# A two-layer graph kernel on one core: landings told by two, slots freed by four, and 544 chunks of pass three gathered early

**Profile.** The page is one execution under the profiler, slowest core; times in us unless marked ns, Lnnn a source line. Parts: engine busy times, 40 slices in busy tenths (PEclk is TensorE's granted clock), DMA queues, the critical chain, the costliest instruction groups (busy, mean ns, idle before and its releaser), DMA issues. The chain is left out here.

```text
span 12028.4 us, 144995 instructions
## 1 busy us (share of the span) xinstructions
PE 8069.4 (67%) x23193; PEld 5461.5 (45%) x23193; DVE 7491.8 (62%) x27417; ACT 1039.1 (9%) x2758; POOL 9000.3 (75%) x9507
## 2 busy tenths in 40 slices
PE   3666666666666666666666666679777766666765
PEld 2444444444444444444444444444556444444543
DVE  6666667667666666666665554444777555555656
ACT  1011111111111111111100000014000000000001
POOL 7777777777777777777777777766777777777776
PEclk8555555555555555555555555569555555555555
DMA  4222222222222222222222222249322222222222
GB/s 129 53 53 53 53 53 53 53 53 53 53 53 53 74 53 53 53 53 53 53 53 53 53 53 58 53 164 364 92 71 71 55 53 53 53 53 53 53 53 66
DMA packets 493316, 824.60 MB, mean 69 GB/s; under 512 B 159644, under 2 KB 325272, under 8 KB 479912
## 3 DMA queue, kind: packets, MB, share of 16 engines
q0 software_dynamic: 303136, 621.43, 20.2%
q10 hardware_dynamic: 51534, 121.58, 2.7%
q1 hardware_dynamic: 137786, 72.31, 2.1%
HBM read 663.57 MB, written 151.10 MB: 68 GB/s over the span
## 5 line engine op out<-in xcount | busy, mean ns | idle before, releaser
L730 PE MATMUL bank<-rings,O 128*128 x20496 | 7413.9, 482 | 3708.4 <-SPq L491 3195.5
L730 PEld LDWEIGHTS bank<-rings,O 128*128 128x128 f32 x20496 | 4990.8, 309 | 6110.7 <-issue 6074.9
L579 POOL DMA_INDIRECT rings<-gather_table,walk x6250 | 5907.1, 945 | 1915.6 <-issue 1869.6
L1362 DVE TENSOR_TENSOR base<-base,bank 128x128 f32 x6444 | 1859.7, 289 | 2846.4 <-PE bank L730 2766.2
L607 POOL DMA_INDIRECT rings<-typed_rows,base x2877 | 2719.0, 945 | 923.0 <-issue 847.2
L1486 DVE TENSOR_TENSOR base<-base,bank 128x129 f32 x3804 | 1102.9, 290 | 1400.1 <-PE bank L730 1335.7
L1354 DVE TENSOR_SCALAR O<-iota_f,walk 128x128 f32<-128x128 f32 x6444 | 1869.1, 290 | 0.4
L1439 DVE TENSOR_SCALAR O<-iota_f,tabs 128x128 f32<-128x128 f32 x3804 | 1359.2, 358 | 1.2
L874 ACT COPY bank<-base 128x256 f32<-128x256 f32 (+1 forms) x921 | 333.5, 362 | 4769.3 <-DVE base L1220 4171.2
L1220 DVE COPY_PREDICATED base<-bank,held 128x256 f32<-128x256 int32 (+1 forms) x921 | 459.8, 499 | 0.0
L1217 DVE COPY_PREDICATED base<-bank,base 128x256 f32<-128x256 int32 (+1 forms) x921 | 459.6, 499 | 0.0
(11 more groups left out here) (187 smaller groups left out, 1736.5 us busy)
## 6 DMA issues: line engine op xcount, KB each, us to landing
rings<-gather_table,walk POOLq DMA_INDIRECT x6250, 2.5
typed_rows<-work ACTq DMA_DIRECT2D x66, 1024.0 KB, 7.6
rings<-typed_rows,base POOLq DMA_INDIRECT x3125, 2.5
typed_rows<-base ACTq DMA_DIRECT2D x32, 1024.0 KB, 7.8
early_rows<-rings SPq DMA_DIRECT2D x31, 512.0 KB, 11.4
rings<-early_rows SPq DMA_DIRECT2D x248, 64.0 KB
gather_table<-work SPq DMA_DIRECT2D x15, 448.0 KB, 4.3
residual<-work SPq DMA_DIRECT2D x14, 448.0 KB, 3.4
```

Of the source, the lines that this page charges most:

```text
L579: pool.indirect_dma_start(ring3[:, n % SLOTS, 0:D], None, tabs_d[p], rows_at(src_t[:, n:n + 1])) \
L730: pe.matmul(to[:, 0:width], O[:, o, :], rings[:, bass.ds(slot * HW, width)], start=True, stop=True).then_inc(step_summed[p], 1)
L1362: dve.tensor_tensor(y, y, of[:, 0:D], ALU.add).wait_op(step_summed[p], s + 1, "sem-ge") \
```

**Starting point.**

| what | before |
|---|---|
| time, median of 3 runs | 12030.24 us (12028.07 to 12031.36) |
| the profiled execution, its own time | 12030.22 us |
| its span | 12028.4 us |
| GpSimd (POOL) busy | 9000.3 us (75%) |
| TensorE (PE) busy | 8069.4 us (67%) |
| VectorE (DVE) busy | 7491.8 us (62%) |
| ScalarE (ACT) busy | 1039.1 us (9%) |

**Task.**

```python
# layer 0: two rounds of normalised neighbour sums
for _ in range(2):
    msgs = x[row] * norm[:, None]
    x = segment_sum(msgs, col, num_segments=n)
    out = out + x
# layer 1: one sum over typed rows, then a layer norm and a self product
W = einsum('tb,bio->tio', alpha, weight)             # 16 types
h_all = einsum('ni,tio->tno', x, W)
msgs = h_all[edge_type, col] * norm_w[:, None]
h = segment_sum(msgs, row, num_segments=n)
```

**Patch.** Three things change.

- Two neighbouring slots share one landing semaphore, and the relay tells TensorE of two chunks at once (`PAIR`).
- The relay tells GpSimd of free slots by four instead of by two (`FREED`).
- `EARLY` grows from 248 chunks (every fourth of 35 to 1023) to 544 (every third of 36 to 1665). It now reaches into the fourth piece, so its gathers wait for more typed blocks in turn.

```diff
+    PAIR, FREED = 2, 4
...
-    EARLY = list(range(SLOTS + 3, 2 * GC, 4))
+    EARLY = list(range(SLOTS + 4, SLOTS + 4 + 3 * 544, 3))
...
-        rows_gathered = several("rows_gathered", SLOTS)
+        rows_gathered = several("rows_gathered", SLOTS // PAIR)
...
                 for n in range(CHUNKS + BEHIND):
-                    if n < CHUNKS:
-                        if n in landing_of[p]:
-                            sp.wait_ge(rows_gathered[n % SLOTS], landing_of[p][n])
-                        else:
-                            r = early_at[n]
-                            sp.wait_ge(x_or_early_loaded[r % XS], x_total[r % XS] + 16 * (r // XS + 1))
-                        sp.sem_inc(landed[p], 1)
-                    if p == 2 and n + FETCH_LEAD in early_at:
-                        r, slot = early_at[n + FETCH_LEAD], (n + FETCH_LEAD) % SLOTS
-                        sp.dma_start(ring3[:, slot, 0:D], early_d[r * P:(r + 1) * P, :]) \
-                            .then_inc(x_or_early_loaded[r % XS], 16)
+                    if n < CHUNKS and (n % PAIR == PAIR - 1 or n == CHUNKS - 1):
+                        pair = range(n // PAIR * PAIR, n + 1)
+                        for q in pair:
+                            if q not in landing_of[p]:
+                                r = early_at[q]
+                                sp.wait_ge(x_or_early_loaded[r % XS], x_total[r % XS] + 16 * (r // XS + 1))
+                        direct = [landing_of[p][q] for q in pair if q in landing_of[p]]
+                        if direct:
+                            sp.wait_ge(rows_gathered[n % SLOTS // PAIR], direct[-1])
+                        sp.sem_inc(landed[p], len(pair))
+                    ahead = range(n + FETCH_LEAD + 1 - PAIR, n + FETCH_LEAD + 1) if p == 2 and n % PAIR == PAIR - 1 else ()
+                    for q in ahead:
+                        if q in early_at:
+                            r = early_at[q]
+                            sp.dma_start(ring3[:, q % SLOTS, 0:D], early_d[r * P:(r + 1) * P, :]) \
+                                .then_inc(x_or_early_loaded[r % XS], 16)
...
                     m = n - BEHIND
-                    if 0 <= m < CHUNKS - SLOTS and (m % 2 or m == CHUNKS - SLOTS - 1):
+                    if 0 <= m < CHUNKS - SLOTS and (m % FREED == FREED - 1 or m == CHUNKS - SLOTS - 1):
...
                         sp.wait_ge(step_summed[p], blk + (first_step(p, m) + 1))
-                        sp.sem_inc(slot_free[p], 1 + m % 2)
+                        sp.sem_inc(slot_free[p], m % FREED + 1)
...
                 sp.dma_start(early_d[k * BATCH * P:(k + 1) * BATCH * P, :].rearrange("(q p) f -> p q f", p=P),
                              ring3[:, h:h + BATCH, 0:D]).then_inc(early_stored[k % STAGES], 16)
...
             need = [pool.value_load(dst[(g + 1) * GC * P - 1:(g + 1) * GC * P].unsqueeze(0))
-                    .with_bounds(min_val=0, max_val=N - 1) for g in range(2)]
+                    .with_bounds(min_val=0, max_val=N - 1) for g in range(piece_of(EARLY[-1]) + 1)]
```

More of the change, by code:

```diff
@@ L399, in build @@
                     for k, g in enumerate(ORDER)}
-        filled, landing_of, staging_of = [0] * SLOTS, [{}, {}, {}], {}
+        filled, landing_of, staging_of = [0] * (SLOTS // PAIR), [{}, {}, {}], {}
         for p in range(3):
@@ L404, in build @@
                 for r in range(len(EARLY)):
-                    filled[r % SLOTS] += 16
-                    staging_of[r] = filled[r % SLOTS]
+                    filled[r % SLOTS // PAIR] += 16
+                    staging_of[r] = filled[r % SLOTS // PAIR]
             for n in range(CHUNKS):
                 if p < 2 or n not in early_at:
-                    filled[n % SLOTS] += 16
-                    landing_of[p][n] = filled[n % SLOTS]
+                    filled[n % SLOTS // PAIR] += 16
+                    landing_of[p][n] = filled[n % SLOTS // PAIR]
         def piece_of(n):
@@ L482, in relay @@
                     sp.sem_inc(landed[p], 16)
-                held_word = -1
                 for n in range(CHUNKS + BEHIND):
-                    if n < CHUNKS:
-                        if n in landing_of[p]:
-                            sp.wait_ge(rows_gathered[n % SLOTS], landing_of[p][n])
-                        else:
-                            r = early_at[n]
-                            sp.wait_ge(x_or_early_loaded[r % XS], x_total[r % XS] + 16 * (r // XS + 1))
-                        sp.sem_inc(landed[p], 1)
-                    if p == 2 and n + FETCH_LEAD in early_at:
-                        r, slot = early_at[n + FETCH_LEAD], (n + FETCH_LEAD) % SLOTS
-                        sp.dma_start(ring3[:, slot, 0:D], early_d[r * P:(r + 1) * P, :]) \
-                            .then_inc(x_or_early_loaded[r % XS], 16)
+                    if n < CHUNKS and (n % PAIR == PAIR - 1 or n == CHUNKS - 1):
[14 more added lines that the diff above has]
+                                .then_inc(x_or_early_loaded[r % XS], 16)
                     if p == 2 and n >= SLOTS and n % 8 == 0 and (n - SLOTS) // 8 < GROUPS:
@@ L499, in relay @@
                     m = n - BEHIND
-                    if 0 <= m < CHUNKS - SLOTS and (m % 2 or m == CHUNKS - SLOTS - 1):
+                    if 0 <= m < CHUNKS - SLOTS and (m % FREED == FREED - 1 or m == CHUNKS - SLOTS - 1):
                         at = column(p, m)
[L502 to L505, removed]
+                        word = sp.value_load(ends[p // 2][0:1, at // 4:at // 4 + 1]) \
+                            .with_bounds(min_val=0, max_val=(1 << 28) - 1)
                         blk = (word >> (7 * (at % 4))) % P if at % 4 else word % P
                         sp.wait_ge(step_summed[p], blk + (first_step(p, m) + 1))
-                        sp.sem_inc(slot_free[p], 1 + m % 2)
+                        sp.sem_inc(slot_free[p], m % FREED + 1)
             for p in range(2):
@@ L528, in _ @@
                 h = k % STAGES * BATCH
-                for r in range(k * BATCH, (k + 1) * BATCH):
-                    sp.wait_ge(rows_gathered[r % SLOTS], staging_of[r])
+                for r in range(k * BATCH + PAIR - 1, (k + 1) * BATCH, PAIR):
+                    sp.wait_ge(rows_gathered[r % SLOTS // PAIR], staging_of[r])
                 sp.dma_start(early_d[k * BATCH * P:(k + 1) * BATCH * P, :].rearrange("(q p) f -> p q f", p=P),
@@ L579, in _ @@
                     pool.indirect_dma_start(ring3[:, n % SLOTS, 0:D], None, tabs_d[p], rows_at(src_t[:, n:n + 1])) \
-                        .then_inc(rows_gathered[n % SLOTS], 16)
+                        .then_inc(rows_gathered[n % SLOTS // PAIR], 16)
             pool.wait_ge(step_summed[1], STEPS)
@@ L596, in _ @@
                                         rows_at(idx_s[:, column(2, n):column(2, n) + 1])) \
-                    .then_inc(rows_gathered[r % SLOTS], 16)
+                    .then_inc(rows_gathered[r % SLOTS // PAIR], 16)
             for n in range(CHUNKS):
```

**Estimate beforehand.** GpSimd was taken to bound all three passes at one gather per 1.25 us. From 12030 us, minus 46 for the closed hole, plus 2 for coarser messages, came 11,986 us, range 11,974 to 12,008.

**Effect.** The kernel needs nearly the same time, 0.27% less.

| | before | after |
|---|---|---|
| time, median of 9 runs | 12028.42 us (12023.76 to 12031.36) | 11994.13 us (11993.53 to 11998.00) |
| span of the profiled execution | 12028.4 us | 11991.7 us |

The ratio is 0.9973, with a 95% interval of 0.9964 to 0.9982: 34.3 us faster. Of the spans of the two profiled executions, it is 36.7 us.

What follows compares the result with a forecast made beforehand.

Steps and rivals of the forecast that it cites:

- 46.6 us hole: GpSimd, 32 slots filled, waits 46.6 us for the first freed one; closing it moves everything behind up about 46 us.
- 296 more gathers end the early stretch 370 us later, near 8,707 us: Ahead of pass three: 296 x 1.25 = 370 us more early gathers, so typed rows are complete and the hole closes.
- The rest keeps up at 0.70 us per step: Chunks 36 to 1665: GpSimd's two gathers per three chunks allow 0.70 us per step, against 0.78 before; GpSimd stays the limit.
- The witness: Stretch of the profile before: with a backlog, the chain ran 36 steps in 20 us, 0.56 us per step, under the old relay.
- the rival of a relay stuck at 0.94 us per chunk: Relay and fetches hold 1,630 chunks at 0.94 us, losing some 170 us: about 12,155 us; any slower outcome was given 0.10.
- PAIR and FREED do nothing in passes one and two: Passes one and two: fewer SyncE messages take nothing from GpSimd's pace of one gather per 1.25 us, so nothing is gained.
- 2 us for the coarser messages: Whole kernel: an allowance of 2 us lost to coarser SyncE messages, added to the forecast time.
- 945 ns for a fixed price: GpSimd in all three passes: each gather takes 0.945 us plus 0.30 us unexplained, one per 1.25 us as its own pace.

Runs made afterwards that it cites:

- the bitwise form of the waits: Kernel before with register waits written `& (P - 1)` in place of `% P`: 12034.96 us, ratio 1.0002 (0.9993 to 1.0011).

**Why the prediction was right, and where its gain was 10 us off.**

It held in direction and range: 11,986 us was forecast, with 11,974 to 12,008, and 11,994 us was measured, 8 us later than forecast. The forecast gain was 44 us; 34 came. (The kernel before, at 12,030 us in the forecast, has a median of 12,028 us over nine runs.)

**The main cause.** GpSimd issues a gather every 1.25 us through all three passes and sets the time. The change removes no gather; it fills one 46.6 us hole in which GpSimd waited for the first freed slot, because TensorE was still at the typed rows. The wait began at 8376.45 us, and TensorE's timeline of before shows its last matmuls of the typed stage end at 8413.95 and the first step of pass three begin at 8421.00:

```profile
8410.13 3.60 PE L785 MATMUL bank<-work,held 128*128 128x512 f32 x8
8413.57 0.38 PE L791 MATMUL bank<-base,held 128*128 128x128 f32 x2
8421.00 4.24 PE L730 MATMUL bank<-rings,O 128*128 x20 [7.05 <-SPq L491]
```

After the change the same wait is the usual 0.30 us. That the hole is the cause was shown by size: with the coarser messages in place (landings told by two, slots freed by four), 16 more early chunks shrank it from 46.65 to 25.3 us and the time fell by 19.6 us; 40 more shrank it to 1.5 us and the time fell by 42.2 us. Of the 296 chunks that the change moves, 40 do nearly all the work.

**Step by step.**

- *296 more gathers end the early stretch 370 us later, near 8,707 us, and the first free slot is told before it is wanted.* The last early gather began at 8707.23 us, and no gather of pass three waited for SyncE longer than 0.3 us.
- *The rest keeps up at 0.70 us per step.* It did, at 428 steps in 300 us. The witness was a stretch of the profile before in which a backlog had run at 0.56 us per step; its granted clock was 0.83, and that of pass three after 0.60 and 0.61, so it was not quite the case that it stood for. With the early chunks alone, under the old messages, 0.70 us was held as well, at 0.52 and 0.57, so the rival of a relay stuck at 0.94 us per chunk (12,155 us) was not near.
- *PAIR and FREED do nothing in passes one and two.* Busy and idle time of their gathers went from 7822.7 to 7825.1 us. With the coarser messages alone the hole stayed at 46.65 us and nothing was gained: 12052.2 us against 12043.2 for the kernel before on that chip.
- *2 us for the coarser messages, the only loss in the sum.* This is the term that was mis-sized. In the two profiled executions the hole gave 46.6 us and the span 36.7, so 9.9 us were lost. 6.9 us of them are longer gathers in pass three: busy time 2719.0 + 234.8 us before, 2446.5 + 514.2 after. Another 2.2 us lie ahead of the early stretch (first early gather at 8026.37 us before, 8028.52 after), less than the 7.6 us by which nine runs of the kernel before differ, and 0.5 behind the last gather (50.9 and 51.4 us from its start to the end of the span). The prediction took 945 ns for a fixed price, and a few gathers pay more. How much of the loss is the messages' own isn't settled: alone they took 9.0 us more than the kernel before, with 2.5 us, within its uncertainty, for the bitwise form of the waits; and the early chunks without them gained 39.0 us, which is 7.6 short of the hole too.

**Which gathers are longer.** The longest ones stand beside 14 additions of VectorE in pass three, which add a bias row to the node sums and read two SBUF tiles. The timeline after shows one (start, duration, engine, line):

```profile
9178.18 0.94 POOL L610 DMA_INDIRECT rings<-typed_rows,base  x1 [0.30 <-issue]
...
9178.95 1.08 DVE L1497 TENSOR_TENSOR walk<-walk,rows 128x896 f32<-128x896 f32 x1
9179.43 1.43 POOL L610 DMA_INDIRECT rings<-typed_rows,base  x1 [0.30 <-issue]
...
9181.16 0.94 POOL L610 DMA_INDIRECT rings<-typed_rows,base  x1 [0.30 <-issue]
```

The gather that began ahead of the addition took 0.94 us. The one that began within it took 1.43 and ended some 0.8 us after the addition did (9180.86 and 9180.03). The Trainium skill, page "SBUF — State Buffer", section "Who interferes with whom", says that a VectorE instruction with two SBUF inputs contends with a GpSimd instruction that reads SBUF (the gather reads its row numbers there), that the shared port pair is an exclusive lock, and that issue order decides who blocks. A gather begun first that keeps its 0.94 us, and one begun second that ends some 0.8 us after the addition, agree with that. The same section infers that such additions leave the making of DMA descriptors alone; here the gather as a whole was lengthened by 0.49 us, and for the gather the measurement decides. Whether it was held in the reading of its row numbers or in the making of descriptors, this trace doesn't tell.

All 9 gathers of over 1.1 us in pass three after, and all 7 before, lie on these additions; together they take 4.6 us more than as many of 0.944 us after, and 2.4 us more before, so some 2 of the 6.9 us. In the eight kernels' traces 6 to 10 of the 14 additions catch a gather, 10 in the whole change with the bitwise form and 8 in the kernel before with it, so these 2 us may be chance. Most of the rest is in gathers of 0.97 to 1.10 us: 39 in pass three before, with its early gathers, and 134 after; they take 4.4 us more in excess of 0.944 us each. The five kernels with the coarser messages had 107 to 134 of them (112 with the messages alone), the three without had 39 to 61 (52 with the bitwise form alone, 61 with the early chunks alone); so these go with the messages. With them TensorE waits for SyncE less often, 3,855 times after and 6,162 before, and so works in larger bursts. What in such a burst lengthens a gather was not tried, and stays open.

**What to carry to other kernels.**

Where one engine issues a fixed number of equally dear instructions, count its idle holes before you move its work about: moving can win the holes and no more. Size the move by the hole (46.6 us over 1.25 us is 38 gathers) and not by what fits. Making SyncE's messages cheaper brought nothing here: GpSimd's waits for them stayed within its own gap of 0.3 us, but for the one of 46.6 us, and behind that one stood TensorE's work.

**What the runs showed of the hardware.**

Telling landings by two lowered TensorE's busy time and won no time. The pages' first lines, with the coarser messages alone and then with the early chunks alone:

```profile
PE 7245.4 (60%) x23193; PEld 5382.3 (45%) x23193; DVE 7347.4 (61%) x27417; ACT 1038.0 (9%) x2758; POOL 9020.7 (75%) x9507
```

```profile
PE 7991.7 (67%) x23193; PEld 5470.3 (46%) x23193; DVE 7473.1 (62%) x27417; ACT 1036.0 (9%) x2758; POOL 9018.8 (75%) x9507
```

The same 23,193 matmuls count 746 us less of busy time where two chunks are told at once. The two kernels differ in their early chunks too, but so do the kernel before (8069.4 us) and the one with the early chunks alone, and these are 78 us apart. The granted clock isn't what parts them: in the window from 1,000 to 3,900 us, within the first two passes, it was 0.52 in both, and 5,502 matmuls were busy for 1691.0 us with the coarser messages and 5,503 for 1908.5 with the early chunks alone. What goes with it in the rows is that TensorE waits for SyncE 3,991 times in place of 5,495, so more steps follow one another without a wait. The end of a matmul is modelled in these profiles, so busy time that overlaps is in part a matter of counting. None of it was on the path.

The pace of the gathers also differs from run to run and, it seems, from chip to chip. With the same kernel before, the three chips took 12028.4, 12043.2 and 12032.4 us; the 6,250 gathers of passes one and two were busy for 5907.1 us in the kernel before on the first, and for 5918.1 us with the coarser messages alone on the second, where the whole change had 5908.8 us on the first. Scaled to all 9,375 gathers, the 9.3 us between the last two are 14 us, some 40% of what the change brought, so times are compared with the kernel before on the same chip. One chip isn't steady either: on the third, these gathers were busy for 5911.1 us in the kernel before with the bitwise form and for 5927.2 us in the whole change with it, in the execution of 12022.66 us, some 25 us above the other seven of that kernel. So a single profiled execution doesn't settle a few microseconds.
